# Recurrence stage: tokens added to four mixed projections on TensorE instead of GpSimd, with a new order on every engine

## What was changed

For four of the five mixed inputs (decay, keys, receptance, gate) nobody adds the tokens any more. TensorE multiplies the stationary weights by `dx * (maa + m)` and then by `x`, accumulating both products in one bank (`of_mixed`). For the values VectorE adds the tokens (`add_tokens`). GpSimd's `mixed` is gone, and `mix` writes straight into `xs`. The order of the calls changes on all four engines: the transposes, `values(p, 1)` and `lora_in` stand at the head of TensorE's round; the second `receive` of a pair moves into the next round, behind that round's first `key_values`; `normed` opens VectorE's round and `shift` follows `scan_forward`; both `decays` stand together on ScalarE.

```diff
@@ -1958,7 +1958,6 @@
             d, t_in, t5a, t5b, ew = R_BUF[0], R_BUF[1], R_BUF[2], R_BUF[3], R_BUF[3]
             xs = R_BUF[4:9]
             y_all, sq_all = R_BUF[9:11]
-            um = R_MORE[0:2]
             r_of, gate_of, g_of = R_MORE[2:4], R_MORE[4:6], R_MORE[6:9]
             k_all = R_MORE[9]
             x3 = XP[:, :, 1:SEQ + 1]
@@ -2013,37 +2012,39 @@
                         else:
                             mm(bank(f % 3), w("r_w2b", rows=32), t5b[0:32, :], start=True, stop=True).then_inc(r_mp, 1)
 
+                    def of_mixed(out_bank, stationary, f):
+
+                        mm(out_bank, stationary, xs[f], start=True, stop=False)
+                        return mm(out_bank, stationary, x3, start=False, stop=True)
+
                     def decay_in(p):
 
                         if not exists(p):
                             return
-                        pe.wait_ge(r_x5, 5 * p + 1)
                         pe.wait_ge(r_u, 5 * p + 3)
-                        mm(PS[0:64, 2, :], w("r_dw1"), xs[0], start=True, stop=True).then_inc(r_dwp, 1)
+                        of_mixed(PS[0:64, 2, :], w("r_dw1"), 0).then_inc(r_dwp, 1)
 
                     def keys(p):
 
                         if not exists(p):
                             return
-                        pe.wait_ge(r_x5, 5 * p + 2)
                         pe.wait_ge(r_u, 5 * p + 4)
-                        mm(bank(0), w("r_wk"), xs[1], start=True, stop=True).then_inc(r_kp, 1)
+                        of_mixed(bank(0), w("r_wk"), 1).then_inc(r_kp, 1)
 
                     def receptances(p):
 
                         if not exists(p):
                             return
-                        pe.wait_ge(r_x5, 5 * p + 4)
                         pe.wait_ge(r_u, 5 * p + 5)
-                        mm(bank(1), w("r_wr"), xs[3], start=True, stop=True).then_inc(r_rp, 1)
+                        of_mixed(bank(1), w("r_wr"), 3).then_inc(r_rp, 1)
 
                     def gates(p):
 
                         if not exists(p):
                             return
-                        pe.wait_ge(r_x5, 5 * p + 5)
+                        pe.wait_ge(r_u, 5 * p + 5)
                         pe.wait_ge(r_edw, p + 1)
-                        mm(bank(2), w("r_wg"), xs[4], start=True, stop=True).then_inc(r_gp, 1)
+                        of_mixed(bank(2), w("r_wg"), 4).then_inc(r_gp, 1)
 
                     def decay_out(p):
 
@@ -2064,7 +2065,7 @@
 
                         if not exists(p):
                             return
-                        pe.wait_ge(r_x5, 5 * p + 3)
+                        pe.wait_ge(r_x5, p + 1)
                         if 2 * p + b:
                             pe.wait_ge(r_kv, 2 * p + b)
                         for v in range(8):
@@ -2107,26 +2108,26 @@
                         last.then_inc(r_out, 1)
 
                     for p in range(-3, NPAIR + 1):
+                        turn_normed(p + 1)
+                        values(p, 1)
+                        lora_in(p + 1)
                         lora_out(p + 1, 0)
+                        group_means(p - 1)
                         lora_out(p + 1, 1)
-                        group_means(p - 1)
                         lora_out(p + 1, 2)
                         lora_out(p + 1, 3)
-                        values(p, 1)
+                        lora_out(p + 1, 4)
                         decay_in(p + 1)
-                        lora_out(p + 1, 4)
+                        keys(p + 1)
                         receptances(p + 1)
-                        keys(p + 1)
                         gates(p + 1)
+                        group_variances(p - 1)
                         output_gate(p + 1)
                         decay_out(p + 1)
-                        group_variances(p - 1)
                         values(p + 1, 0)
-                        turn_normed(p + 2)
                         output(p - 1)
                         read_state(p, 0)
                         read_state(p, 1)
-                        lora_in(p + 2)
 
                 @block.scalar
                 def _(act):
@@ -2138,7 +2139,9 @@
                             return
                         act.wait_ge(ht_psum, p + 1)
                         if p:
-                            act.wait_ge(r_x5, 5 * p)
+                            act.wait_ge(r_x5, p)
+                            for signal in (r_dwp, r_kp, r_rp, r_gp):
+                                act.wait_ge(signal, p)
                         A(x3, bank(0).rearrange("p (b t) -> p b t", b=NSEQ), ACT.Identity).then_inc(ht_ready, 1)
 
                     def tanh_tables(p):
@@ -2248,20 +2251,20 @@
                         A(sq_all, sq_all, ACT.Exp, scale=-0.5, bias=log_half[:]).then_inc(r_sd, 1)
 
                     for p in range(-3, NPAIR + 1):
-                        decays(p, 1)
-                        tanh_tables(p + 1)
                         lora_tanh(p + 1)
                         decay_tanh(p + 1)
+                        take_keys(p + 1)
+                        squares(p - 1)
                         take_receptances(p + 1)
-                        take_keys(p + 1)
                         take_gates(p + 1)
                         gate_tanh(p + 1)
-                        squares(p - 1)
                         exp_tables(p + 1)
                         deviation(p - 1)
                         decay_exp(p + 1)
                         decays(p + 1, 0)
+                        decays(p + 1, 1)
                         take_normed(p + 2)
+                        tanh_tables(p + 2)
 
                 @block.vector
                 def _(dve):
@@ -2302,9 +2305,17 @@
                         if not exists(p):
                             return
                         dve.wait_ge(r_mp, 5 * p + f + 1)
-                        if 5 * p + f >= 2:
-                            dve.wait_ge(r_x5, 5 * p + f - 1)
-                        STT(um[(5 * p + f) % 2], bank(f % 3), w("r_maa", f, 1), d, ALU.add, ALU.mult).then_inc(r_u, 1)
+                        if p:
+                            dve.wait_ge((r_dwp, r_kp, r_vp, r_rp, r_gp)[f], 2 * p if f == 2 else p)
+                        STT(xs[f], bank(f % 3), w("r_maa", f, 1), d, ALU.add, ALU.mult).then_inc(r_u, 1)
+
+                    def add_tokens(p):
+
+                        if not exists(p):
+                            return
+                        dve.wait_ge(r_u, 5 * p + 3)
+                        v3 = xs[2].rearrange("p (b t) -> p b t", b=NSEQ)
+                        TT(v3, v3, x3, ALU.add).then_inc(r_x5, 1)
 
                     def key_values(p, b):
 
@@ -2387,26 +2398,27 @@
 
                     TS(half_gb[:], w("r_gb"), 0.5, None, ALU.mult).then_inc(r_half, 1)
                     for p in range(-3, NPAIR + 1):
+                        normed(p + 1)
+                        pair_moments(p + 3)
                         key_values(p, 0)
-                        shift(p + 1)
+                        receive(p - 1, 1)
                         scan_forward(p, 0)
                         gate_output(p - 1)
+                        shift(p + 1)
+                        scan_backward(p, 0)
+                        key_values(p, 1)
                         mix(p + 1, 0)
+                        centre(p - 1)
                         mix(p + 1, 1)
-                        scan_backward(p, 0)
                         mix(p + 1, 2)
-                        centre(p - 1)
-                        key_values(p, 1)
                         mix(p + 1, 3)
                         mix(p + 1, 4)
                         scan_forward(p, 1)
+                        add_tokens(p + 1)
                         scan_backward(p, 1)
-                        pair_moments(p + 3)
-                        normed(p + 2)
                         finish(p - 1)
                         receive(p, 0)
                         add_output(p - 1)
-                        receive(p, 1)
                     dve.wait_ge(x_out, NPAIR)
 
                 @block.gpsimd
@@ -2417,17 +2429,6 @@
 
                         if exists(p):
                             inverse_deviation(pool, p)
-
-                    def mixed(p, f):
-
-                        if not exists(p):
-                            return
-                        pool.wait_ge(r_u, 5 * p + f + 1)
-                        pool.wait_ge(ht_ready, p + 1)
-                        if p:
-                            pool.wait_ge((r_dwp, r_kp, r_vp, r_rp, r_gp)[f], 2 * p if f == 2 else p)
-                        TT(xs[f].rearrange("p (b t) -> p b t", b=NSEQ), um[(5 * p + f) % 2].rearrange("p (b t) -> p b t", b=NSEQ),
-                           x3, ALU.add).then_inc(r_x5, 1)
 
                     def add_states(p, b):
 
@@ -2441,14 +2442,9 @@
                         last = nc.gpsimd.memset(DEC[b][:, :, SEQ:RUN], 0.0)
                     last.then_inc(r_pad, 1)
                     for p in range(-3, NPAIR + 1):
```

(7 more changed lines are left out.)

## The computation

```python
xc = conv(x, conv_w)                 # three taps along time, per channel
dx = xc - x
xxx = x + dx * maa_x
t5 = tanh(xxx @ maa_w1).reshape(B, T, 5, 32)
m = einsum('btfc,fcd->fbtd', t5, maa_w2)
xw = x + dx * (maa_w + m[0])
xk = x + dx * (maa_k + m[1])
xv = x + dx * (maa_v + m[2])
xr = x + dx * (maa_r + m[3])
xg = x + dx * (maa_g + m[4])
r, k, v, g = xr @ Wr, xk @ Wk, xv @ Wv, silu(xg @ Wg)
w_log = -exp(time_decay + tanh(xw @ decay_w1) @ decay_w2)
# 16 heads of 8 channels, state S of 8 x 8 a head
# forward:  S = exp(w)*S + k v ;  y_f = r S
# backward: y_b = r S ;  S = exp(w)*(S + k v)
y = (y_f + y_b) * sigmoid(dx @ gate_w + gate_b)
yn = group_norm(y) * ln_w + ln_b
out = yn * g @ Wo
```

## Baseline

| | |
|---|---|
| median of 3 executions | 2160.18 us (2158.92 to 2165.75) |
| profiled execution, its own time | 2163.03 us |
| its span | 2161.1 us |
| TensorE busy in the span | 1822.0 us (84%) |
| VectorE | 1454.7 us (67%) |
| ScalarE | 1035.1 us (48%) |
| GpSimd | 387.3 us (18%) |
| granted TensorE clock, mean | 0.859 of full speed |

### Profiler output for the unedited kernel

One profiled execution on the slowest core, in us unless ns is written; L12 is line 12 of the kernel. 1 busy time (PEld: TensorE's weight loads), 2 busy tenths in 40 slices (PEclk: granted clock), 3 DMA queues, 4 the chain that ended last, 5 costly groups with the idle time before them and its releaser, 6 DMA issues. The chain is left out here.

```text
span 2161.1 us, 32508 instructions
## 1 busy us (share of the span) xinstructions
PE 1822.0 (84%) x12000; PEld 1283.9 (59%) x12000; DVE 1454.7 (67%) x3033; ACT 1035.1 (48%) x1587; POOL 387.3 (18%) x303
## 2 busy tenths in 40 slices
PE   5799985899976773899979978787788759997999
PEld 4688864788853442565568844343444435664888
DVE  4465554456548996566456659999999956663665
ACT  3344433434423221244444459989898823443443
POOL 1222220222224452000023210000000020000332
PEclk9899997899977896699989977769676557999999
DMA  4000000000010000000000000000000000000000
GB/s 180 1 1 1 1 1 0 1 1 1 1 59 0 1 0 0 1 2 2 2 1 1 1 1 1 1 1 1 1 1 1 1 1 1 2 2 1 6 6 11
DMA packets 5098, 15.98 MB, mean 7 GB/s; under 512 B 208, under 2 KB 4304, under 8 KB 4432
## 3 DMA queue, kind: packets, MB, share of 16 engines
q1 hardware_dynamic: 4944, 13.91, 1.7%
HBM read 12.86 MB, written 1.05 MB: 6 GB/s over the span
## 5 line engine op out<-in xcount | busy, mean ns | idle before, releaser
L933 DVE TENSOR_TENSOR SCR<-SCR,PS 128x512 f32<-128x512 f32 x320 | 219.3, 686 | 307.6 <-ACT SCR L863 301.4
L863 ACT ACTIVATE SCR<-PS 128x512 f32<-128x512 f32 x320 | 190.6, 596 | 426.2 <-PE PS L795 416.0
L806 PEld LDWEIGHTS PS<-W,SCR 128*128 128x128 f32 (+1 forms) x2560 | 335.2, 192 | 28.0
L806 PE MATMUL PS<-W,SCR 128*128 128x128 f32 (+1 forms) x2560 | 336.7, 275 | 0.0
L793 PE MATMUL PS<-ROWS 128*128 128x512 f32 (+1 forms) x640 | 281.3, 439 | 6.3 <-DVE SCR L933 6.2
L1006 POOL TENSOR_TENSOR ROWS<-W,ROWS 128x704 fp32r<-128x704 f32 (+1 forms) x128 | 194.3, 1518 | 502.2 <-ACT ROWS L834 502.2
L476 POOL TENSOR_TENSOR rstd<-var,minus_half 128x2 f32<-128x2 f32 x96 | 65.8, 703 | 1099.3 <-DVE var L459 1098.9
L795 PE MATMUL PS<-ROWS 128*128 128x512 f32 (+1 forms) x640 | 255.3, 399 | 0.0
L794 PE MATMUL PS<-ROWS 128*128 128x512 f32 (+1 forms) x640 | 255.0, 398 | 0.0
L488 PE MATMUL PS<-SCR 128*32 128x256 f32 (+1 forms) x3072 | 189.1, 375 | 5.2 <-DVE YALL L1816 4.9
L1222 ACT ACTIVATE SCR<-PS 128x768 f32<-128x768 f32 x128 | 103.7, 810 | 147.7 <-PE PS L1125 146.6
(11 more groups left out here) (263 smaller groups left out, 3170.6 us busy)
## 6 DMA issues: line engine op xcount, KB each, us to landing
W<-in_w SPq DMA_DIRECT2D x1, 4418.0 KB, 15.9
W<-in_w SPq DMA_DIRECT2D x1, 3072.0 KB, 10.4
W<-in_w SPq DMA_DIRECT2D x1, 2106.0 KB, 19.7
W<-in_w SPq DMA_DIRECT2D x1, 1484.0 KB, 22.8
XALL<-in_x SPq DMA_DIRECT2D x4, 256.0 KB, 5.5
out<-XALL SPq DMA_DIRECT2D x4, 256.0 KB, 2.3
W<-in_w SPq DMA_DIRECT2D x1, 456.0 KB, 3.7
```

Source lines behind the costliest of these rows:

```text
L806: last = mm(bank(5 + ge % 2, t * D, t * D + D), m_hid[0:m, g % 3, t * P:t * P + P], w(pre + "_down", u * D, D, rows=m), start=(g % nch == ...
L863: A(m_sg[0:m, g % 3, :], PS[0:m, 1 + g % 2, :], ACT.Silu).then_inc(m_silu, 1)
L933: TT(m_hid[0:m, g % 3, :], m_sg[0:m, g % 3, :], PS[0:m, 3 + g % 2, :], ALU.mult).then_inc(m_h, 1)
```

## Forecast, written ahead of the run

VectorE was taken to set the pace of the recurrence stage, the only stage affected. Gains of 5 + 4 + 1 less a cost of 3 made 7 us less: 2153 us forecast, range 2143 to 2167.

## Measured

Change in run time: -0.58%.

The changed kernel takes 2146.75 us, the median of 7 runs (2144.51 to 2153.68); the kernel before takes 2159.92 us beside it (2158.47 to 2165.75). The ratio is 0.9942 with a 95% interval of 0.9927 to 0.9958: 9 to 16 us, about 12.5, less. The profiled execution has a span of 2144.0 us (before 2161.1).

The account below looks back on a forecast made before the run.

Parts of the forecast that it names:

- The prologue: Before the stage's first key-values product: TensorE's second products, with nothing hiding them, cost 3 us net of GpSimd's leaving additions.
- What bounds the stage: Recurrence stage: VectorE sets the pace and TensorE waits for it; VectorE loses no work and gains one token addition.
- the scans would lose their excess: VectorE in the recurrence stage: a backward scan of 5.23 us would take an estimated 4.4 undisturbed by GpSimd.
- The first pair: Pair 0: from 46.0 us to about 41, a gain of 5; VectorE's work some 35, TensorE's longer chain holding back.
- The second and third pair: Following pairs: each saves about 3 us of normalisation and 2 of scans, pays 0.7 plus 2 to 4; 4 in all.
- The last pair: Pair 3: its scans gain 1 us; the moved product, 2.3 us, returns there and takes off part of the rest.
- The strongest way to the other side: Every pair: TensorE stays slower through eight passes, finish waits for the variance, about 49 us a pair; kernel near 2167 us.

## Afterwards

### Why the prediction was right on the side and the range, and short by half on the size

**Main cause.** GpSimd's twenty additions of 128x512 and VectorE's two-input instructions kept each other from reading the on-chip memory. Taking the additions away, with the calls in the old order, brought the kernel from 2159.2 to 2149.6 us; the new order with the additions left on GpSimd, in one block between its two state sums, brought only 2157.1 us. Putting additions that nobody waits for into the changed kernel took it from 2146.8 to 2157.3 us; fills of about the same undisturbed length, which read nothing, left it at 2146.0 us. So those 10.5 us are neither GpSimd's being busy nor a wait for its results, but come from reading at the same time. In the traces 2.8 us of the difference can only be a consequence of it: they stand in the last pair, where GpSimd adds nothing and a scan waits 2.0 us for TensorE's reads. In the kernel before, VectorE also waited for GpSimd, 4.37 us in one place behind its lengthened sums; that wait went together with the additions, and no run gives its share apart. The Trainium skill, page "SBUF — State Buffer", section "Who interferes with whom", says that a VectorE instruction with two inputs there contends with a GpSimd instruction that reads it, "not with one that only writes it", and that one in a two-port mode, which takes a single input, contends with GpSimd too. This case agrees with the first: scans took 5.50 us beside additions and 4.43 us beside fills. It fits the second, as fills slowed the one-input normalisation from 1.11 to 2.38 us, but no trace records the mode. The rest of the gain, some 2 to 3 us, is the new order's; that is little more than the spread of these runs, whose intervals overlap (0.9935 to 0.9965 without the new order, 0.9927 to 0.9958 with it).

The forecast was a sum over parts of the stage. The prologue runs from VectorE's first instruction in the stage to its first product of keys and values; a pair (512 tokens, four pairs in all) runs from its first such product to that of the next pair, the last one to the end of the stage.

**What bounds the stage** was said to be VectorE, and it held: its busy time fell by 14.8 us and the stage by 13.5 us, with its idle time up by only 1.2 us. That the scans would lose their excess held too: 77.3 us before, 71.8 us after.

**The prologue**, forecast to cost 3 us for the second products, gained 1.1 us (33.6 to 32.5 us). This is the term with the wrong sign. The products do cost 3.4 us there in the new order, as the kernel without them showed (29.1 us, not 32.5). What the forecast left out is the order: the old one put the fifth low-rank product behind the decay projection, which waited for GpSimd. The new order with one product and GpSimd's additions took 29.1 us for the prologue, and the old order with two products took 34.1.

**The first pair**, forecast to come down from 46.0 to about 41 us because TensorE's longer chain would hold the next pair back, came down to 37.3 us. VectorE's own work had been put near 35 us and took 36.4. The normalisation, which was to come down, did not: 4.64 us before and 4.60 us after, as it still met a state sum on GpSimd. Most of the 8.7 us is work that the new order moved: 3.8 us for the moments (the sums for the normalisation), which now stand in the prologue, where VectorE waits for TensorE anyway (2.4 of them were two tiny variance operations stretched beside a state sum), and 2.2 us for one product with the receptance, which returned in the next pair. The scans gave 1.9 us and waits 1.3 us; the new addition took 0.6 us. TensorE's chain did not hold VectorE back, which stood idle for 0.9 us: after its first products TensorE ran at the faster of its two levels, 1.02 us each, where the forecast had feared 2.07. The mean granted clock of the stage rose from 0.77 to 0.81.

**The second and third pair** were forecast to gain 2 to 4 us between them, 4 in the sum, and gained 4.9 us. The number is near, but by luck: each was to save about 3 us of a slowed normalisation, and only the second had one (4.64 us before, 1.11 after), together with a wait of 4.37 us ahead of it. The third gained where the forecast had nothing, by a multiplication and a scaling that end the output of the pair before it and had met a state sum (2.39 and 3.91 us in the trace of before, 0.69 and 0.55 in that of after). Both saved 1.9 us on the scans, as forecast. In both VectorE now waits 4.5 us for ScalarE's deviation ahead of those operations (none and 1.8 us before), where 2 to 4 us of new waits had been allowed.

**The last pair** was forecast to gain 1 us from its scans and to take back part of 2.3 us for the product that moved into it; it lost 1.1 us. Its scans did not change (18.5 us before, 18.6 after): with no next pair to project, GpSimd had no additions there. The moved product cost its 2.3 us, and 0.9 us of a wait for TensorE went.

In sum, 7 us were forecast for the stage and 13.5 us came in the trace, 12.5 us in the medians' ratio. Against the forecast the prologue gave 4.1 us more, the first pair 3.7 and the two next 0.9, and the last pair gave 2.1 us less. So the side and the range held, with VectorE's path and the scans read rightly, while the terms beside them missed in both directions.

**The strongest way to the other side** was TensorE staying at its slower level through eight passes and about 49 us in every pair. It did not come: the passes run without gaps, and most at the faster level. With the sixteen second products left out, the kernel took 2146.2 us, so they cost nothing on balance. Less work on TensorE made the last multiplications of the output begin 2.5 us earlier in their pair, but just after GpSimd's state sum had begun (3.51 us for a multiplication of 0.69 us), and left the state reads at a lower granted clock, 0.71 in place of 1.00 (9.98 us for what took 7.43), after TensorE had stood idle for 3.7 us instead of 0.9.

### What to carry to other kernels

Before giving an elementwise operation to a free GpSimd, look at what VectorE runs at that moment: two-input instructions that both read from the on-chip memory stretch on both sides (five additions took 14.00 us instead of 5.73, a scan 5.50 instead of 4.43), and the cost hides in VectorE's busy time, not in a wait. A group's mean against the shortest duration of the same shape shows it. A wait that covers such a collision may be worth nothing: shortened, it lets the next instruction begin inside the collision.

### What the runs showed of the hardware that was not expected

GpSimd's fills of 128x1024 took 1.05 us each (6.30 us for six) with a scan running beside them, and the scan kept its 4.43 us, while additions of about the same undisturbed length cost 10.5 us over the kernel. A tiny operation suffered no less than a large one: two variance operations on 128x2 elements that met a state sum on GpSimd took 2.73 us together in the kernel before, and 0.29 us where they met none. And with 16 fp32 products left out on TensorE, its granted clock in the stage was 0.77 in place of 0.81 and its reads of the state took longer, so that the time stayed the same.
